# Decoder layer on one core: query parts in two buffers, key rows fetched through two engines' queues, last writes awaited one program later

## The chip, the cores and the metric

The kernel runs on one core of a Trainium2 chip. The core has five instruction streams that run side by side and meet only at semaphores: TensorE (PE in the profile, its weight loads PEld), VectorE (DVE), ScalarE (ACT), GpSimd (POOL) and SyncE (SP). In this kernel SP issues nearly all DMA transfers. The metric is the device time of one execution in microseconds (us).

## The reference

One decoder layer over x, 2048 tokens of 256 numbers, with a context of 1601 rows of 256:

```
x = x + attn(layernorm(x))              # gated linear attention, 16 heads
x = x + xattn(layernorm(x), ctx, ctx)   # 16 heads of 16, bias on q, k, v, o
x = x + ffn(layernorm(x))               # 16 experts, the best 4 per token

# the middle line, which the change touches:
Q = (query @ W_q.T + b_q)   K = (key @ W_k.T + b_k)   V = (value @ W_v.T + b_v)
scores = einsum('bhqd,bhkd->bhqk', Q, K) / sqrt(16)
out = einsum('bhqk,bhkd->bhqd', softmax(scores), V) @ W_o.T + b_o
```

## The kernel before, in words

The kernel is written as programs that follow each other. In a program each engine has its own list of instructions; between two programs all engines meet at a barrier, so the next one starts when the slowest engine has reached the end of its list. Four programs follow each other:

1. Linear attention (to 249 us of the profiled execution). Its side work is the cross-attention's keys: every key is split into three bfloat16 parts whose sum is nearly the float32 value, and written to DRAM (`k_parts`, semaphore `k_out`).
2. Preparation of the cross-attention (lines 780 to 1004; 249 to 343 us). The change lies here. The 2048 queries are worked through in four blocks b of 512 (`NB`, `BLK`).
3. A fallback that all engines skip when a bound on the scores allows it (`If` on `exact`).
4. Cross-attention, routing and experts (346 us to the end). PE computes scores for one group of heads after another; ACT takes the exponential (line 1323); PE weights the values. The first scores wait for the key rows in the tile `arena` (`k_row`) and for the first block's query rows in the tile `q_room` (`s_qop`).

Program 2 does for every block: PE takes mean and variance (lines 953, 959), DVE centres and normalises (876, 884), PE multiplies by W_q (968), ACT adds the bias and writes `qq` (847). DVE then splits `qq` into three bfloat16 parts in the tile `qp`: `first_parts` writes part 0 (line 890) and the rest (893), `other_parts` writes parts 1 and 2 (897, 899). SP writes the three parts to DRAM (`q_parts`, line 810). From the query's length ACT makes a shift for the exponent (856, 858), which SP writes too (812). In between PE and DVE make the value tiles (984, 911). DVE's list is written out by hand: the parts of block b-1 are made inside the turn of block b.

There is one `qp`. So `first_parts(b)` waits until the parts of block b-1 have left for DRAM (`s_qout`), and everything behind it in DVE's list waits too.

SP's list in program 2: one load of a bias, then six transfers that copy the key parts from DRAM into 6 times 16 partitions of `arena` (line 804, `k_row`) and a row of constants (805); then for each block the three part writes and the shift write. After block 2 it waits for what it has written so far and issues 24 loads of query rows of block 0 (line 767) and 4 of their shifts (772), in four groups of 7, then the writes of block 3. It ends with two waits:

```
sp.wait_ge(s_mout, 16 * NB)
sp.wait_ge(s_qout, 16 * 3 * NB)
```

so that program 2 ends only when all parts and shifts are in DRAM. A wait is in the engine's list: what stands behind it on that engine doesn't start.

Of the kernel before, what the change touches and what calls it, by code (L numbers as in the profile page):

```python
# [7 lines left out]
ALU = mybir.AluOpType  # L8
ACT = mybir.ActivationFunctionType
F32 = mybir.dt.float32  # L10
BF16 = mybir.dt.bfloat16
# [4 lines left out]
P = 128  # L16
N = 2048
D = 256
KD = D // P
H = 16  # L20
HD = D // H
BLK = 512
NB = N // BLK
# [4 lines left out]
KEYS = 1601  # L28
# [49 lines left out]
def decoder_layer(nc, d):  # L78


    with ExitStack() as ctx:
# [3 lines left out]
        def sem(name):  # L85
            return ctx.enter_context(nc.semaphore(name))
# [44 lines left out]
        Q_PART, K_PART = (0, 0, 1, 1, 0, 2), (0, 1, 0, 1, 2, 0)  # L131
# [647 lines left out]
        with ExitStack() as st, nc.Block() as block:  # L779
            def sbk(name, shape, dt=F32):  # L780
                return st.enter_context(nc.sbuf_tensor(name, shape, dt))
# [2 lines left out]
            q_bias = sbk("q_bias", [P, KD])  # L784
            qq = sbk("qq", [P, KD, BLK])
            q_sq = sbk("q_sq", [P, KD, BLK])
            qp = sbk("qp", [P, 3, KD, BLK], BF16)
            q_len = sbk("q_len", [H, NB, BLK])
            shift = sbk("shift", [H, NB, BLK], BF16)
            b_top = sbk("b_top", [H, NB])  # L790
# [2 lines left out]
            k_row, vps, v_in, v_set, ld_bv = (sem("k_" + n) for n in ("row", "vps", "v_in", "v_set", "ld_bv"))  # L793
            s_mean, s_cent, s_sq, s_var, s_lnv, s_rstd, s_xn = (sem("q_" + n) for n in ("mean", "cent", "sq", "var", "lnv", "rstd", "xn"))
            s_bias, s_qps, s_qq, s_qp0, s_qr0, s_qp1, s_qp2 = (sem("q_" + n) for n in ("bias", "qps", "qq", "qp0", "qr0", "qp1", "qp2"))
            s_qsq, s_qlp, s_qlen, s_btop, s_lnb, s_shift, s_bmax, s_few, s_flag, s_qout, s_mout = (sem("q_" + n) for n in (
                "qsq", "qlp", "qlen", "btop", "lnb", "shift", "bmax", "few", "flag", "qout", "mout"))

            @block.sync
            def _(sp):  # L800
                sp.dma_start(x_bv[:], d["x_bv"].partition_broadcast(P)).then_inc(ld_bv, 16)
                sp.wait_ge(k_out, 16 + 16 * 3 * NB)
                for r, n in enumerate(K_PART):
                    sp.dma_start(k_op[r * HD:(r + 1) * HD], k_dram[n].rearrange("(h j) n -> j h n", j=HD)[:, :, 0:KEYS]).then_inc(k_row, 16)
                sp.dma_start(k_op[SHIFT:SHIFT + 1], n_dram[0:H * KEYS].rearrange("(o h n) -> o h n", o=1, h=H)).then_inc(k_row, 16)
                for b in range(NB):
                    sp.wait_ge(s_qp1, b + 1)
                    sp.wait_ge(s_qp2, b + 1)
                    for n in range(3):
                        sp.dma_start(q_dram[n].rearrange("(t p) n -> p t n", p=P)[:, :, b * BLK:(b + 1) * BLK], qp[:, n]).then_inc(s_qout, 16)  # L810
                    sp.wait_ge(s_shift, b + 1)
                    sp.dma_start(m_dram[b], shift[:, b, :]).then_inc(s_mout, 16)
                    if b == 2:
                        sp.wait_ge(s_qout, 16 * 3 * 3)
                        sp.wait_ge(s_mout, 16 * 3)
                        for g in range(4):
                            load_query_parts(sp, 0, g)
                            load_query_shifts(sp, 0, g, s_qop[g])
                sp.wait_ge(s_mout, 16 * NB)
                sp.wait_ge(s_qout, 16 * 3 * NB)  # L820

            @block.gpsimd
            def _(pool):
# [2 lines left out]
            @block.scalar  # L826
            def _(act):
                def squares(b):
                    act.wait_ge(s_cent, b + 1)
                    if b > 0:  # L830
                        act.wait_ge(s_var, b)
                    act.activation(sq[:], cent[:], ACT.Square).then_inc(s_sq, 1)

                def deviations(b):
                    act.wait_ge(s_var, b + 1)
                    act.activation(lnv[:], psum[:, 0, :], ACT.Ln, bias=eps_ln[:, 0:1]).then_inc(s_lnv, 1)
                    act.wait_ge(s_lnv, b + 1)
                    if b > 0:
                        act.wait_ge(s_xn, b)
                    act.activation(rstd[:], lnv[:], ACT.Exp, scale=-0.5).then_inc(s_rstd, 1)  # L840

                def queries(b):
                    for t in range(KD):
                        act.wait_ge(s_qps, KD * b + t + 1)
                        if b > 0 and t == 0:
                            act.wait_ge(s_qp2, b)
                        act.activation(qq[:, t, :], psum[:, 2 + t, :], ACT.Identity, bias=q_bias[:, t:t + 1],
                                       scale=float(HD) ** -0.5).then_inc(s_qq, 1)
                    act.wait_ge(s_qq, KD * b + KD)
                    if b > 0:  # L850
                        act.wait_ge(s_qlp, b)
                    act.activation(q_sq[:], qq[:], ACT.Square).then_inc(s_qsq, 1)

                def shifts(b):
                    act.wait_ge(s_btop, b + 1)
                    act.activation(q_len[:, b, :], q_len[:, b, :], ACT.Ln).then_inc(s_lnb, 1)
                    act.wait_ge(s_lnb, b + 1)
                    act.activation(shift[:, b, :], q_len[:, b, :], ACT.Exp, scale=0.5).then_inc(s_shift, 1)

                act.wait_ge(s_bias, 1)  # L860
                squares(0)
                deviations(0)
                for b in range(NB):
                    queries(b)
                    if b + 1 < NB:
                        squares(b + 1)
                        deviations(b + 1)
                    if b > 0:
                        shifts(b - 1)
                shifts(NB - 1)  # L870

            @block.vector
            def _(dve):
# [11 lines left out]

                def first_parts(b):
                    dve.wait_ge(s_qq, KD * b + KD)
                    if b > 0:
                        dve.wait_ge(s_qout, 48 * b)
                    dve.tensor_copy(qp[:, 0], qq[:]).then_inc(s_qp0, 1)  # L890
                    dve.wait_ge(s_qp0, b + 1)
                    dve.wait_ge(s_qsq, b + 1)
                    dve.tensor_tensor(qq[:], qq[:], qp[:, 0], ALU.subtract).then_inc(s_qr0, 1)

                def other_parts(b):
                    dve.wait_ge(s_qr0, b + 1)
                    dve.tensor_copy(qp[:, 1], qq[:]).then_inc(s_qp1, 1)
                    dve.wait_ge(s_qp1, b + 1)
                    dve.tensor_tensor(qp[:, 2], qq[:], qp[:, 1], ALU.subtract).then_inc(s_qp2, 1)

                def bounds(b):
                    dve.wait_ge(s_qlp, b + 1)
# [98 lines left out]
                pe.matmul(psum[0:1, 7, 0:1], b_low[:], ones[0:H, 0:1], start=True, stop=True).then_inc(s_few, 1)  # L1001


        with ExitStack() as st, nc.Block() as block:  # L1004
            q_all = st.enter_context(nc.sbuf_tensor("q_all", [P, H, BLK], BF16))
            mx = st.enter_context(nc.sbuf_tensor("mx", [P, NC, H], F32))
# [3 lines left out]
            @block.sync  # L1010
            def _(sp):
                with sp.If(sp.value_load(exact[0:1, 0:1], min_val=0, max_val=1)):
                    with sp.Fori(0, NB) as i:
                        sp.wait_ge(x_ms, H * NC * i)
                        for r, n in enumerate(Q_PART):
                            sp.dma_start(q_all[r * HD:(r + 1) * HD], q_dram[n].rearrange("(h j) n -> j h n", j=HD)[:, :, bass.ds(i * BLK, BLK)]).then_inc(x_q, 16)
                        sp.wait_ge(x_mn, i + 1)
                        sp.dma_start(m_dram[bass.ds(i, 1)].rearrange("o h n -> (o h) n"), mx_t[:]).then_inc(x_out, 16)
                    sp.wait_ge(x_out, 16 * NB)
                    for g in range(4):  # L1020
                        load_query_shifts(sp, 0, g, x_out)
                    sp.wait_ge(x_out, 16 * NB + 16 * 4)
# [61 lines left out]
        with ExitStack() as st:  # L1084
# [88 lines left out]

            @block.sync
            def _(sp):
                sp.dma_start(keys[:], d["f_keys"]).then_inc(l_r, 16)
                sp.dma_start(rw[:], d["f_rw"]).then_inc(l_r, 16)
                sp.dma_start(rb[:], d["f_rb"].partition_broadcast(P)).then_inc(l_r, 16)
# [123 lines left out]
            def _(act):  # L1302
# [10 lines left out]
                def steps(i, first):  # L1313
                    for n in range(GR):
                        for e in range(2):
                            step = GR * i + n
                            p = 2 * step + e
                            act.wait_ge(s_sc, p + 1)
                            if step >= 3:
                                act.wait_ge(s_pv, step - 2)  # L1320
                            rows = min(P, KEYS - (n % KT) * P)
                            b = 2 * (p % 3)
                            act.activation(pr[0:rows, step % 3, 2 * e:2 * e + 2, :], psum[0:rows, b:b + 2, :], ACT.Exp).then_inc(s_ex, 1)  # L1323
                        if n == 21 and not first:
                            deviations(i - 1)
                        if n == 43 and not first:
                            weights(i - 1)

                steps(0, True)
                for i in range(1, NB):  # L1330
                    steps(i, False)
# [497 lines left out]
```

## Time and profile before

| | |
|---|---|
| median of 3 runs | 1444.9 us (1444.0 to 1445.47) |
| the profiled execution, its own time | 1439.44 us |
| span of its trace | 1437.5 us |
| PE busy | 1294.6 us, 90% |
| ACT busy | 692.2 us, 48% |
| DVE busy | 448.4 us, 31% |
| POOL busy | 393.4 us, 27% |
| slices of 35.9 us with the lowest PE busy share | the 8th and 9th (252 to 323 us), 5 tenths |

A busy share is a mean over the whole span. PE is busy nine tenths of the time overall, but in program 2 it is the waits between engines and transfers that set the end. Times in the trace are counted from the start of the span. A row such as `[15.01 <-DMA q_parts<-qp]` says that the engine stood idle 15.01 us before the instruction, and what it was that ended the wait. The rows of SP are DMA issues: the time in them is that of the issuing, not of the transfer.

### The profile page before, as it was taken

The numbers are of one execution on the slowest core, as the hardware profiler recorded it, in microseconds if no ns is written. First come the engines' busy times: TensorE is split into PE (matmuls) and PEld (weight loads), VectorE is DVE, ScalarE is ACT, GpSimd is POOL, SyncE is SP. The second block draws the span as 40 slices with busy tenths as digits, with TensorE's granted clock in tenths as the row PEclk, the third lists the DMA queues.
The fourth block names the chain that finished last, engine by engine and source line by source line (L and its number), as shares of the span: only waits on it lengthen the run. The fifth ranks groups of instructions, "written<-read, shape, count | busy, mean of one in ns | idle before, by whom it ended". The sixth has DMA issues, their size and how long they took to land.

```text
span 1437.5 us, 30064 instructions
## 1 busy us (share of the span) xinstructions
PE 1294.6 (90%) x10944; PEld 855.1 (59%) x10944; DVE 448.4 (31%) x812; ACT 692.2 (48%) x1246; POOL 393.4 (27%) x401
## 2 busy tenths in 40 slices
PE   6899998755999999999997349999999999999995
PEld 2365455321333343343342249999999999999995
DVE  2577776442132332332243501111111111111110
ACT  3524542324999998988894013333333333333331
POOL 2231340000000104104114433333333333343331
PEclk9999999977999999999998569999999999999998
DMA  6000000933000100100004047365722542436223
GB/s 222 18 2 19 19 13 11 114 74 104 15 22 13 38 27 13 36 30 13 2 31 177 29 141 273 83 208 150 260 66 36 182 122 36 122 68 212 36 34 76
DMA packets 46736, 113.15 MB, mean 79 GB/s; under 512 B 9185, under 2 KB 32305, under 8 KB 39329
## 3 DMA queue, kind: packets, MB, share of 16 engines
q1 hardware_dynamic: 28290, 87.05, 19.1%
q0 software_dynamic: 18368, 24.98, 9.0%
q8 instruction: 58, 0.95, 0.3%
q14 instruction: 20, 0.16, 0.0%
HBM read 204.50 MB, written 23.07 MB: 158 GB/s over the span
## 4 chain that ended last, share of the span: by engine, by line
PE 70%; POOL 1%; DVE 1%; issue 1%; ACT 1%; DMA 1%; POOLq 0%; DVEq 0%; ACTq 0%
PE psum L1747 20%; PE psum L1755 19%; PE psum L1609 13%; PE psum L1598 12%; PE psum L1623 1%; PE psum L1738 1%; POOL slot_rows L1262 1%; ACT pr L1323 1%; PE psum L1666 1%; PE psum L1640 1%; PE psum L1629 0%; PE psum L1635 0%; PE psum L1667 0%; DMA y_rows<-q_room,idx 0%; DVE rden L1359 0%
## 5 line engine op out<-in xcount | busy, mean ns | idle before, releaser
L1323 ACT ACTIVATE pr<-psum 128x1024 f32<-128x1024 f32 (+1 forms) x416 | 384.6, 1060 | 51.5 <-PE psum L1598 51.4
L1339 ACT ACTIVATE q_room<-psum,arena 128x128 f32<-128x128 f32 x632 | 180.7, 368 | 425.1 <-PE psum L1747 425.1
L1747 PEld LDWEIGHTS psum<-q_room,arena 128*128 128x128 f32 x2528 | 296.6, 193 | 5.8 <-DVE q_room L1556 1.0
L1747 PE MATMUL psum<-q_room,arena 128*128 128x128 f32 x2528 | 297.3, 276 | 1.2 <-DVE q_room L1556 1.2
L1755 PE MATMUL psum<-arena,q_room 128*128 128x256 f32 x1264 | 285.7, 379 | 0.0
L1755 PEld LDWEIGHTS psum<-arena,q_room 128*128 128x128 f32 x1264 | 234.1, 190 | 28.6
L1598 PE MATMUL psum<-q_room,arena 97*32 97x512 bf16 (+1 forms) x3264 | 223.0, 383 | 16.4 <-PEq L1004 16.4
L1609 PE MATMUL psum<-pr,v_pad 128*32 128x512 f32 (+1 forms) x1664 | 223.5, 604 | 2.4 <-ACT pr L1323 1.6
L1282 POOL DMA_INDIRECT y_rows<-q_room,idx x79 | 126.3, 1599 | 300.4 <-DVE q_room L1565 259.6
L1598 PEld LDWEIGHTS psum<-q_room,arena 97*32 97x32 bf16 (+1 forms) x3264 | 95.2, 97 | 178.3 <-issue 133.8
L1563 DVE TENSOR_TENSOR yb<-psum,arena 128x256 f32<-128x256 f32 x79 | 33.5, 425 | 251.9 <-PE psum L1755 251.9
L1556 DVE COPY q_room<-psum 128x256 f32<-128x256 f32 x79 | 33.6, 425 | 240.0 <-PE psum L1738 240.0
L1274 POOL DMA_INDIRECT q_room<-xn_rows,idx x79 | 79.0, 1001 | 63.5 <-POOL idx L1270 62.0
L1262 POOL DMA_INDIRECT slot_rows<-entry,slot_i x64 | 63.9, 999 | 108.8 <-DVE slot_i L1469 90.5
L1609 PEld LDWEIGHTS psum<-pr,v_pad 128*32 128x32 f32 (+1 forms) x1664 | 37.5, 108 | 77.6 <-ACT pr L1323 71.2
L1242 POOL COPY ctx_t<-x_t 128x1024 f32 x4 | 4.1, 1037 | 228.2 <-DVE x_t L1376 228.2
L1738 PE MATMUL psum<-const,q_room 128*128 128x128 f32 x158 | 30.4, 275 | 34.0 <-DMA q_room<-xn_rows,idx 34.0
L1270 POOL COPY idx<-slots 128x1 uint32 x79 | 57.9, 733 | 4.8 <-issue 4.8
L236 POOL TENSOR_TENSOR kf<-ek,rope 128x512 f32<-128x512 f32 x16 | 20.3, 1271 | 126.1 <-ACT ek L302 126.1
L1359 DVE RECIPROCAL rden<-rden 128x512 f32<-128x512 f32 x16 | 53.7, 3353 | 0.6
L1353 DVE COPY osb<-psum 128x512 f32<-128x512 f32 x16 | 11.1, 692 | 104.1 <-PE psum L1609 104.1
L463 DVE TENSOR_TENSOR am<-psum,const 128x1024 f32<-128x1024 f32 x32 | 37.7, 1219 | 9.5 <-PE psum L623 9.5
(216 smaller groups left out, 1070.2 us busy)
## 6 DMA issues: line engine op xcount, KB each, us to landing
arena<-in_f_w_dram SPq DMA_DIRECT2D x81, 1028.0 KB
arena<-in_f_w_dram SPq DMA_DIRECT2D x81, 1024.0 KB
q_room<-q_parts SPq DMA_DIRECT2D x96, 64.0 KB
arena<-k_parts SPq DMA_DIRECT2D x6, 800.5 KB
q_parts<-qp SPq DMA_DIRECT2D x12, 256.0 KB, 2.6
k_parts<-kp SPq DMA_DIRECT2D x12, 208.0 KB, 2.3
y_rows<-ctx_t POOLq DMA_DIRECT2D x4, 512.0 KB, 3.4
xn_rows<-ctx_t POOLq DMA_DIRECT2D x4, 512.0 KB, 3.3
```

What stands on the lines that cost most here:

```text
L1262: pool.indirect_dma_start(out=slot_rows, out_offset=bass.IndirectOffsetOnAxis(ap=slot_i[:, c, k:k + 1].bitcast(U32), axis=0), in_=entry[:, ...
L1270: pool.tensor_copy(idx[:, a:a + 1], slots[:, bass.ds(at, 1)].bitcast(U32)).then_inc(s_idx, 1)
L1274: pool.indirect_dma_start(out=xg[:, a % 4], out_offset=None, in_=xn_rows, in_offset=bass.IndirectOffsetOnAxis(ap=idx[:, a:a + 1], axis=0)) ...
L1282: pool.indirect_dma_start(out=y_rows, out_offset=bass.IndirectOffsetOnAxis(ap=idx[:, a:a + 1], axis=0), in_=yt[:, a % 2], in_offset=None, ...
L1323: act.activation(pr[0:rows, step % 3, 2 * e:2 * e + 2, :], psum[0:rows, b:b + 2, :], ACT.Exp).then_inc(s_ex, 1)
L1339: act.activation(hid[:, a, f, :], psum[:, 2 * a + b, (f % 4) * P:(f % 4 + 1) * P], ACT.Gelu, bias=w1[:, a, KD * F + f:KD * F + f + 1]).the ...
L1359: dve.reciprocal(rden[:], rden[:]).then_inc(s_rd, 1)
L1598: mm = pe.matmul(psum[r:r + part, 2 * (p % 3) + j, :], k_op[0:SHIFT + 1, h, kt * P + r:kt * P + r + part], q_op[0:SHIFT + 1, h, :], start= ...
L1609: mm = pe.matmul(psum[32 * j:32 * j + 32, 6, :], v_pad[0:rows, kt, 4 * g + j, :], pr[0:rows, (GR * i + n) % 3, j, :], start=kt == 0, stop= ...
L1738: mm = pe.transpose(psum[:, 6 + s % 2, k * P:(k + 1) * P], xg[:, s, k * P:(k + 1) * P], ident)
L1747: mm = pe.matmul(psum[:, 2 * a + b, (f % 4) * P:(f % 4 + 1) * P], w1[:, a, k * F + f * P:k * F + (f + 1) * P], xgt[:, a, k, :], start=k == ...
L1755: mm = pe.matmul(psum[:, 4 + a, 0:D], hid[:, a, f, :], w2[:, a, f, :], start=f == 0, stop=f == FF - 1)
```

## The change

It does three things. First, `qp` gets a second buffer: block b uses buffer b modulo 2, each with a semaphore of its own, and `first_parts(b)` waits for the writes of block b-2 instead of b-1. Second, of the seven transfers into `arena` three stay in SP's list and four move to the head of ACT's list. Third, SP issues the loads of query rows of block 0 after block 1 instead of after block 2, and the two waits at the end of its list go to program 4 (`queries_out`), where they stand ahead of SP's first load and of ACT's first exponential, and into the skipped fallback.

```diff
-            qp = sbk("qp", [P, 3, KD, BLK], BF16)
+            qp = sbk("qp", [P, 2, 3, KD, BLK], BF16)
...
+            s_qout = [sem("q_qout_%d" % n) for n in range(2)]
+
+            def load_key_parts(engine, r):
+                engine.dma_start(k_op[r * HD:(r + 1) * HD], k_dram[K_PART[r]].rearrange("(h j) n -> j h n", j=HD)[:, :, 0:KEYS]).then_inc(k_row, 16)
 
             @block.sync
             def _(sp):
                 sp.dma_start(x_bv[:], d["x_bv"].partition_broadcast(P)).then_inc(ld_bv, 16)
                 sp.wait_ge(k_out, 16 + 16 * 3 * NB)
-                for r, n in enumerate(K_PART):
-                    sp.dma_start(k_op[r * HD:(r + 1) * HD], k_dram[n].rearrange("(h j) n -> j h n", j=HD)[:, :, 0:KEYS]).then_inc(k_row, 16)
-                sp.dma_start(k_op[SHIFT:SHIFT + 1], n_dram[0:H * KEYS].rearrange("(o h n) -> o h n", o=1, h=H)).then_inc(k_row, 16)
+                for r in (0, 1, 2):
+                    load_key_parts(sp, r)
                 for b in range(NB):
                     sp.wait_ge(s_qp1, b + 1)
                     sp.wait_ge(s_qp2, b + 1)
                     for n in range(3):
-                        sp.dma_start(q_dram[n].rearrange("(t p) n -> p t n", p=P)[:, :, b * BLK:(b + 1) * BLK], qp[:, n]).then_inc(s_qout, 16)
+                        sp.dma_start(q_dram[n].rearrange("(t p) n -> p t n", p=P)[:, :, b * BLK:(b + 1) * BLK], qp[:, b % 2, n]).then_inc(s_qout[b % 2], 16)
                     sp.wait_ge(s_shift, b + 1)
                     sp.dma_start(m_dram[b], shift[:, b, :]).then_inc(s_mout, 16)
-                    if b == 2:
-                        sp.wait_ge(s_qout, 16 * 3 * 3)
-                        sp.wait_ge(s_mout, 16 * 3)
+                    if b == 1:
+                        sp.wait_ge(s_qout[0], 16 * 3)
+                        sp.wait_ge(s_mout, 16 * 2)
                         for g in range(4):
                             load_query_parts(sp, 0, g)
                             load_query_shifts(sp, 0, g, s_qop[g])
-                sp.wait_ge(s_mout, 16 * NB)
-                sp.wait_ge(s_qout, 16 * 3 * NB)
...
+                act.wait_ge(k_out, 16 + 16 * 3 * NB)
+                for r in (3, 4, 5):
+                    load_key_parts(act, r)
+                act.dma_start(k_op[SHIFT:SHIFT + 1], n_dram[0:H * KEYS].rearrange("(o h n) -> o h n", o=1, h=H)).then_inc(k_row, 16)
                 act.wait_ge(s_bias, 1)
                 squares(0)
...
                 def first_parts(b):
                     dve.wait_ge(s_qq, KD * b + KD)
-                    if b > 0:
-                        dve.wait_ge(s_qout, 48 * b)
-                    dve.tensor_copy(qp[:, 0], qq[:]).then_inc(s_qp0, 1)
+                    if b > 1:
+                        dve.wait_ge(s_qout[b % 2], 48 * (b // 2))
+                    dve.tensor_copy(qp[:, b % 2, 0], qq[:]).then_inc(s_qp0, 1)
...
+        def queries_out(engine):
+            engine.wait_ge(s_qout[0], 16 * 3 * (NB // 2))
+            engine.wait_ge(s_qout[1], 16 * 3 * (NB // 2))
+            engine.wait_ge(s_mout, 16 * NB)
+
...
             @block.sync
             def _(sp):
+                queries_out(sp)
                 sp.dma_start(keys[:], d["f_keys"]).then_inc(l_r, 16)
...
+                queries_out(act)
                 steps(0, True)
```

DVE's and PE's lists keep their order; only their waits change. SP's list changes in program 2. These are its rows in the kernel before, from the load of the key rows to the end of the program (`arena` is the key tile, `q_parts` and `shifts` are in DRAM, `q_room` is the query tile; what follows "x" is how often the row comes in a run):

```order
L804 DMA arena<-k_parts 16x16x1601 [waits k_out]
L804 DMA arena<-k_parts 16x16x1601 x5
L805 DMA arena<-minus_ones 1x25616
...
L810 DMA q_parts<-qp 128x2x512 [waits q_qp2,q_qp1]
L810 DMA q_parts<-qp 128x2x512 x2
L812 DMA shifts<-shift 16x512 [waits q_shift]
L767 DMA q_room<-q_parts 16x4x512 [waits q_mout,q_qout]
...
L812 DMA shifts<-shift 16x512 [waits q_shift]
L779 UNCONDITIONAL_BRANCH [waits q_qout,q_mout]
```

And these are the rows of the changed kernel at the same place; left out are the writes of blocks 0 and 1 and all query loads but the first:

```order
L801 DMA arena<-k_parts 16x16x1601 [waits k_out]
L801 DMA arena<-k_parts 16x16x1601 x2
...
L767 DMA q_room<-q_parts 16x4x512 [waits q_mout,q_qout_0]
...
L813 DMA q_parts<-qp 128x2x512 [waits q_qp2,q_qp1]
L813 DMA q_parts<-qp 128x2x512 x2
L815 DMA shifts<-shift 16x512 [waits q_shift]
L813 DMA q_parts<-qp 128x2x512 [waits q_qp2,q_qp1]
L813 DMA q_parts<-qp 128x2x512 x2
L815 DMA shifts<-shift 16x512 [waits q_shift]
L779 UNCONDITIONAL_BRANCH
```

Three key rows are left at the head, two blocks' writes (before: one) follow the query loads, and the branch that ends the program waits for nothing. ACT's list at the start of program 2, in the changed kernel:

```order
L801 DMA arena<-k_parts 16x16x1601 [waits k_out]
L801 DMA arena<-k_parts 16x16x1601 x2
L864 DMA arena<-minus_ones 1x25616
L833 ACTIVATE sq<-cent 128x1024 [waits q_cent,q_bias]
L837 ACTIVATE lnv<-psum,eps_ln 128x512 [waits q_var]
```

The first three rows are new; what came first before was the row of `sq`.

## Rows read from the trace of the kernel before

**Rows 1.** The chain of waits, 240 to 360 us (start, us, what).

```profile
345.82 3.54 PE psum L1598 x32
```

**Rows 2.** Waits, 225 to 350 us (total us, times, longest us).

```profile
PE psum L1598 <- PEq L1004: 16.4, 1, 16.4
...
DVE qp L890 <- DMA q_parts<-qp: 15.0, 1, 15.0
```

**Rows 3.** Timeline of DVE, program 2 (start, us, instruction, idle before).

```profile
272.33 0.68 DVE L890 CAST qp<-qq 128x1024 bf16<-128x1024 f32 x1
...
284.96 0.49 DVE L911 TENSOR_TENSOR v_pad<-psum,x_bv 128x128 f32<-128x128 f32 x2 [1.98 <-PE psum L984]
300.46 0.69 DVE L890 CAST qp<-qq 128x1024 bf16<-128x1024 f32 x1 [15.01 <-DMA q_parts<-qp]
...
314.83 0.68 DVE L890 CAST qp<-qq 128x1024 bf16<-128x1024 f32 x1
...
331.80 1.23 DVE L899 TENSOR_TENSOR qp<-qq,qp 128x1024 bf16<-128x1024 f32 x1
...
333.34 0.14 DVE L944 TENSOR_SCALAR exact<-psum 1x1 int32<-1x1 f32 x1
```

**Rows 4.** Timeline of SP's DMA issues, 279 to 342 us.

```profile
279.55 1.42 SPq L810 DMA_DIRECT2D q_parts<-qp  x3
289.23 0.34 SPq L812 DMA_DIRECT2D shifts<-shift  x1
...
325.62 0.33 SPq L812 DMA_DIRECT2D shifts<-shift  x1
327.11 2.70 SPq L767 DMA_DIRECT2D q_room<-q_parts  x6
...
339.58 1.46 SPq L810 DMA_DIRECT2D q_parts<-qp  x3
341.08 0.50 SPq L812 DMA_DIRECT2D shifts<-shift  x1
```

**Rows 5.** Waits of SP's queue, 225 to 350 us.

```profile
SPq L820 <- DMA q_parts<-qp: 1.8, 1, 1.8
```

**Rows 6.** Windows: length, engines' busy us, PE clock, DMA share, GB/s.

```profile
6.00:18.00 12.00, 8.54 (x12) 3.48 (x13) 2.19 (x2) 2.37 (x3) 0.00 (x0) 0.86 1.00 402
...
253.00:293.00 40.00, 29.00 (x76) 13.76 (x76) 15.60 (x27) 13.02 (x17) 1.52 (x1) 0.93 1.04 112
294.00:299.00 5.00, 0.00 (x0) 0.00 (x0) 0.00 (x0) 0.00 (x0) 0.00 (x0) 0.50 0.77 185
```

**Rows 7.** Timelines of SP's queue and of ACT, 213 to 256 us.

```profile
213.40 1.42 SPq L228 DMA_DIRECT2D k_parts<-kp  x3
248.87 0.35 SPq L801 DMA_DIRECT2D x_bv<-in_x_bv_dram  x1
249.26 3.68 SPq L804 DMA_DIRECT2D arena<-k_parts  x6
...
255.91 1.06 ACT L832 ACTIVATE sq<-cent 128x1024 f32<-128x1024 f32 x1 [13.09 <-DVE cent L876]
```

**Rows 8.** DMA issues by tile: count, KB each, median us to landing.

```profile
arena<-k_parts SPq DMA_DIRECT2D x6, 800.5 KB
q_parts<-qp SPq DMA_DIRECT2D x12, 256.0 KB, 2.6
k_parts<-kp SPq DMA_DIRECT2D x12, 208.0 KB, 2.3
```

**Rows 9.** Issues that touch `q_parts`: ns min/median/max, first and last start.

```profile
L767 SPq DMA_DIRECT2D q_room<-q_parts x96: 312/374/1732, 327.1 to 662.3; - x96
```

**Rows 10.** Timeline at the start of program 4, 345 to 358 us.

```profile
346.92 11.23 ACT L1323 ACTIVATE pr<-psum 128x1024 f32<-128x1024 f32 x12 [16.80 <-PE psum L1598]
...
350.55 0.18 DVE L1502 TENSOR_TENSOR ksq<-keys 128x32 f32<-128x32 f32 x1
...
357.36 0.62 PE L1680 MATMUL psum<-ksq,ones 128*128 128x16 f32 x4
```

More of the change, by code:

```diff
@@ L795, in decoder_layer @@
             s_bias, s_qps, s_qq, s_qp0, s_qr0, s_qp1, s_qp2 = (sem("q_" + n) for n in ("bias", "qps", "qq", "qp0", "qr0", "qp1", "qp2"))
-            s_qsq, s_qlp, s_qlen, s_btop, s_lnb, s_shift, s_bmax, s_few, s_flag, s_qout, s_mout = (sem("q_" + n) for n in (
-                "qsq", "qlp", "qlen", "btop", "lnb", "shift", "bmax", "few", "flag", "qout", "mout"))
+            s_qsq, s_qlp, s_qlen, s_btop, s_lnb, s_shift, s_bmax, s_few, s_flag, s_mout = (sem("q_" + n) for n in (
+                "qsq", "qlp", "qlen", "btop", "lnb", "shift", "bmax", "few", "flag", "mout"))
+            s_qout = [sem("q_qout_%d" % n) for n in range(2)]
+            def load_key_parts(engine, r):
+                engine.dma_start(k_op[r * HD:(r + 1) * HD], k_dram[K_PART[r]].rearrange("(h j) n -> j h n", j=HD)[:, :, 0:KEYS]).then_inc(k_row, 16)
             @block.sync
@@ L887, in first_parts @@
                     dve.wait_ge(s_qq, KD * b + KD)
-                    if b > 0:
-                        dve.wait_ge(s_qout, 48 * b)
-                    dve.tensor_copy(qp[:, 0], qq[:]).then_inc(s_qp0, 1)
+                    if b > 1:
+                        dve.wait_ge(s_qout[b % 2], 48 * (b // 2))
+                    dve.tensor_copy(qp[:, b % 2, 0], qq[:]).then_inc(s_qp0, 1)
                     dve.wait_ge(s_qp0, b + 1)
                     dve.wait_ge(s_qsq, b + 1)
-                    dve.tensor_tensor(qq[:], qq[:], qp[:, 0], ALU.subtract).then_inc(s_qr0, 1)
+                    dve.tensor_tensor(qq[:], qq[:], qp[:, b % 2, 0], ALU.subtract).then_inc(s_qr0, 1)
                 def other_parts(b):
                     dve.wait_ge(s_qr0, b + 1)
-                    dve.tensor_copy(qp[:, 1], qq[:]).then_inc(s_qp1, 1)
+                    dve.tensor_copy(qp[:, b % 2, 1], qq[:]).then_inc(s_qp1, 1)
                     dve.wait_ge(s_qp1, b + 1)
-                    dve.tensor_tensor(qp[:, 2], qq[:], qp[:, 1], ALU.subtract).then_inc(s_qp2, 1)
+                    dve.tensor_tensor(qp[:, b % 2, 2], qq[:], qp[:, b % 2, 1], ALU.subtract).then_inc(s_qp2, 1)
                 def bounds(b):
@@ L1012, in _ @@
                 with sp.If(sp.value_load(exact[0:1, 0:1], min_val=0, max_val=1)):
+                    queries_out(sp)
+                    for g in range(4):
+                        sp.wait_ge(s_qop[g], 16 * (NPR + 1))
                     with sp.Fori(0, NB) as i:
@@ L1175, in _ @@
             def _(sp):
+                queries_out(sp)
                 sp.dma_start(keys[:], d["f_keys"]).then_inc(l_r, 16)
```

## The prediction

> **What bounds the kernel now.** I read the chain of waits first. From 345.82 us, the first score matmul of program 4 [rows 1], it runs almost only through PE to the end of the span (70% of it is PE). Program 4 is a long piece paced by its own matmuls; nothing in it changes but two waits at its head. So the question is when it starts: each microsecond by which that matmul comes earlier shortens the run by one, and nothing else in the change can.
>
> Then the waits of program 2. Two matter [rows 2]: DVE stands 15.0 us before one `qp` copy, for the write of the last parts to DRAM; and PE stands 16.4 us before the first score, for the barrier, so for another engine's list. DVE's timeline says which copy: the second (block 1), ready at 285.45 (284.96 + 0.49) and begun at 300.46 [rows 3]. SP's timeline says why: the parts of block 0 were issued at 279.55 [rows 4], 30 us behind the key rows [rows 7], and from 253 to 293 us the transfer engines are taken throughout (share 1.04) at 112 GB/s; only then do the parts move, at 185 GB/s until 299 [rows 6]. At the end, DVE's last work is done at 333.48 (333.34 + 0.14) [rows 3], but SP issues query loads from 327.11 to 339.5, then block 3's parts, until 341.58 (341.08 + 0.50) [rows 4], and waits 1.8 us more for them to land [rows 5]. 345.82 - 341.58 - 1.8 = 2.4 us remain for barriers and the skipped program.
>
> **1. Two buffers.** `first_parts(1)` waits for no transfer any more. Without the stall a block takes 13.1 us (285.45 - 272.33), so `first_parts(2)` comes at about 298.5 where it was at 314.83 [rows 3]: 16.3 us earlier. This is more than the 15.0 us of idle time, since PE's granted clock had fallen to 0.50 of its 2.4 GHz in the stall [rows 6]. Copies, subtractions and writes stay as many as before; the second buffer costs space and no time.
>
> The stall could go to block 2, which needs the buffer of block 0. Those parts landed at about 300.4 before; if nothing moved faster, `first_parts(2)` would stand 1.9 us from 298.5. If the key rows end a few microseconds earlier, it does not stand at all: block 0's parts need only the 2.6 us of an undisturbed write from 279.55 on [rows 8]. Block 3 needs block 1's buffer at about 312; those parts are issued at 292.6, so they have 19 us.
>
> **2. Key rows through two queues.** Six transfers of 800.5 KB [rows 8] at 112 GB/s explain the 44 us up to 294. With 128 partitions as destination, the same engines at share 1.00 moved 402 GB/s [rows 6]; here, with 16, they are as taken and move a quarter. So their packets wait for something else than the engines' own rate, and two transfers to different partitions could overlap. The bounds from these rows are 112 GB/s (ends at 294, no gain) and 402 GB/s (some 12 us, ends at 263). I take a clear speed-up: the destinations of the two queues never coincide. The Trainium skill (SBUF — State Buffer, Door 1: The DMA port swizzle) says that 16 partitions reach 4 of 16 ports, at about 109 GB/s; the 112 of rows 6 agree, and since by its table rows 0 and 3, 1 and 4, 2 and 5 use different ports, an estimate from it is twice the rate, with the end near 272. For the sum the end matters only up to about 293.
>
> ACT's cost: its wait for `k_out` is over at once, as the last key parts were issued at 213.40 and take 2.3 us to land [rows 7, 8]. Four issues on ACT are not in the trace. SP's six took 3.68 us [rows 7], 0.6 each; the longest like it took 1.73 us [rows 9]. That makes 2.4 to 6.9 us, and what hides it is ACT's wait for `cent`: the program starts at 248.87 and its first square at 255.91 [rows 7], so 7.0 us are free. I take nothing; behind `sq` stands the whole chain of block 0, so each microsecond above 7.0 would cost one.
>
> **3. Query loads after block 1, waits moved.** SP's list sets the end, so I follow it. Shift 0 was issued at 289.23 [rows 4] without a stall ahead of it; shift 1 follows one block later, at 302.3. It hangs on the deviations of block 3, not on `first_parts(2)`. SP then waits for it to land: 1.5 us before (327.11 - 325.62), so to 303.8. The 28 loads take 12.4 us, 327.11 to 339.5 [rows 4], so to 316.2. Queued behind them are block 2's parts, ready since 305.5, but nobody reuses their buffer: no cost. They and their shift take 1.9 us, to 318.1. Block 3's last part was ready at 333.03 (331.80 + 1.23) [rows 3], now at 316.7, so its issues follow at once, 1.46 + 0.50 [rows 4], to 320.1. DVE is done at 333.48 - 16.3 = 317.2. SP ends last, by 3 us, and waits for nothing. With the 2.4 us of barriers the first score is at **322.5**.
>
> The waits reappear in program 4. The last writes issued by 320.1 land by about 322.2 (2.6 us after issue [rows 8]). SP meets them at 322.3 and its first loads may slip by some tenths; their first user on PE's path ran 6.8 us after its data (350.55 to 357.36) [rows 10]. ACT's first exponential comes 1.1 us after the first score (346.92 - 345.82) [rows 10], at 323.6. Both are covered. A landing 2 us later than I think would cost PE about 0.7 us. The query rows' loads are issued by 316.2, 6 us ahead of use.
>
> **The sum.** 345.82 - 322.5 = 23.3 us: 16.3 from the stall and 7.0 from SP's tail. The profiled execution took 1439.44 us, 1.94 more than its span of 1437.5; less 23.3 is 1416.1. The median of the timed runs is 5.5 us above the profiled one, and I keep that distance: 1444.9 - 23.3 = **1421.6 us**, 1.6% faster.
>
> **Rivals.**
>
> *A: the second queue moves nothing faster.* For it: the transfer engines' share is already 1.04 [rows 6]. Against it: the same share carried 402 GB/s. Then `first_parts(2)` stands 1.9 us, block 3's parts are ready at 318.6 instead of 316.7, and SP, ready at 318.1, waits 0.5 us: 1422.1 us. The Trainium skill (DMA: Bandwidth & Descriptors, Rules for kernel authors) says just this, that spreading transfers over issuing engines gives no bandwidth, since all run on the same 16 engines and interleave. Chance 0.3, inside my range, because the second buffer already hides what it would cost.
>
> *B: the tail doesn't shrink.* Something besides SP holds the barrier some 12.3 us (345.82 - 333.48) after DVE's last work. For it: PE's 16.4 us of idle time name only the barrier [rows 2]. Against: SP's issues fill nearly all of it [rows 4]. Then only 16.3 us are gained: 1428.6 us. Chance 0.06.
>
> *C: the two streams disturb each other, and the key rows come later than now; slower than before.* Every transfer engine then alternates between two destinations. Each microsecond by which block 0's parts land after 300.4 pushes `first_parts(2)`, the landing of shift 1 and so the query loads by the same. With parts landing at L, shift 1 is in DRAM at about L + 5 (block 1's 768 KB at 185 GB/s take 4.2), the loads end at L + 17.4, SP at L + 21.3, the first score at L + 23.7. That is 345.8 at L = 322, so it decides from a fetch of 66 us instead of 44, or 75 GB/s instead of 112. At 60 GB/s (82 us) the score comes 16 us late: 1461 us. Nothing in the profile speaks for less than 112. Chance 0.04 for slower, 0.03 for a loss that only eats the gain up.
>
> *D: a moved wait bites*: the last writes land late and ACT's first exponential, with all behind it, slips by 2 to 4 us: 1425 us. Chance 0.07.
>
> **How the numbers follow.** Forecast 0.5 and A 0.3 lie between 1420 and 1423. If SP's list were shorter than I think, DVE's end (317.2 + 2.4 = 319.6) would bound the gain at 26.2: 1418.7. Runs of before spread by 1.5 us. So the low end is 1418; the high end takes in D and reaches to just short of B: 1427.5. Slower than before is C; no change needs C with about the full gain lost. This kernel's runs tell a difference from about 0.2% (2.9 us) on: faster 0.93, same 0.03, slower 0.04.
>
> **What would show it.** Right: DVE's `qp` copies about 13.1 us apart with no wait for `q_parts`; the transfer share back near nothing well ahead of 290; the last SP issue of program 2 near 320; the first score near 322.5; everything behind it in step with before. Wrong in step 1: a wait of some microseconds at the third `qp` copy. Wrong in step 2: 112 GB/s until 294 (A) or longer (C), or `sq` of block 0 later than 255.91. Wrong in step 3: the first score more than 3 us behind SP's last issue, or a wait for `q_parts` or `shifts` ahead of the first exponential.

## The result, and the profile after

| | before | after |
|---|---|---|
| median of the timed runs | 1444.45 us (4 runs) | 1420.46 us (4 runs, 1419.66 to 1422.15) |
| ratio | | 0.9839, 95% interval 0.9821 to 0.9857 |
| span of the profiled execution | 1437.5 us | 1418.2 us |
| first score matmul of program 4 | 345.82 us [rows 1] | 324.24 us |
| SP's first issue of program 2 | 248.87 us [rows 7] | 249.86 us |
| length of program 2, the difference of the two | 96.95 us | 74.38 us |

The change makes the kernel 1.6% faster; 1421.6 us were predicted. The medians differ by 24.0 us, and program 2 is 22.6 us shorter. The two profiled spans differ by less, 19.3 us, because the rest happened to be slower in the profiled execution of after: program 1, which has the same code, by 1.0 us (249.86 - 248.87), and the stretch from the first score to the end by 2.3 us (1418.2 - 324.24 = 1093.96, before 1091.68). Over all the profiled executions below the start of program 2 lies anywhere from 248.9 to 253.7 us and the last stretch takes 1091.3 to 1094.1 us, with no relation to the edits (the last section shows what part of it is). The timed runs of the kernel before spread more widely: the 26 that were taken beside the changed kernel and the experiments lie from 1439.71 to 1447.72 us. Inside program 2 the same work repeats better: DVE's first `qp` copy starts 23.41 to 23.60 us after SP's first issue in all ten kernels. So I compare the kernels by the length of program 2, and quote the timed ratio beside it.

The chain of waits, which began program 4 at 345.82 before [rows 1], in the changed kernel:

```profile
324.24 3.60 PE psum L1613 x24
```

The waits of 225 to 330 us. The 15.0 us for `q_parts` of [rows 2] are gone from the list, and what is left before the first score is 9.7 us; DVE stands 5.6 us at the barrier:

```profile
PE psum L1613 <- PEq L1014: 9.7, 1, 9.7
...
DVE ctx_t L1510 <- PEq L1014: 5.6, 1, 5.6
```

DVE's timeline, to be laid beside [rows 3]: the four first copies, 13.0, 13.0 and 14.9 us apart, none with idle time behind a transfer; before the fourth, DVE's wait for PE's lengths; then block 3's last part and the flag `exact`:

```profile
273.31 0.68 DVE L895 CAST qp<-qq 128x1024 bf16<-128x1024 f32 x1
...
286.35 0.68 DVE L895 CAST qp<-qq 128x1024 bf16<-128x1024 f32 x1
...
299.38 0.68 DVE L895 CAST qp<-qq 128x1024 bf16<-128x1024 f32 x1
...
312.54 0.74 DVE L908 TENSOR_SCALAR q_len<-psum,k_len 16x512 f32<-16x512 f32 x1 [5.23 <-PE psum L981]
...
314.28 0.69 DVE L895 CAST qp<-qq 128x1024 bf16<-128x1024 f32 x1
...
317.00 1.23 DVE L904 TENSOR_TENSOR qp<-qq,qp 128x1024 bf16<-128x1024 f32 x1
318.14 0.48 DVE L916 TENSOR_TENSOR v_pad<-psum,x_bv 65x128 f32<-65x128 f32 x2
318.54 0.13 DVE L949 TENSOR_SCALAR exact<-psum 1x1 int32<-1x1 f32 x1
```

SP's issues from the first of program 2 on, beside [rows 4]. The query loads begin at 304.74, 1.5 us after the shift of block 1, and the last issue ends at 321.66; the first score comes 2.6 us later:

```profile
249.86 0.35 SPq L805 DMA_DIRECT2D x_bv<-in_x_bv_dram  x1
...
280.52 4.83 SPq L813 DMA_DIRECT2D q_parts<-qp  x3
290.21 0.34 SPq L815 DMA_DIRECT2D shifts<-shift  x1
293.56 1.43 SPq L813 DMA_DIRECT2D q_parts<-qp  x3
303.25 0.34 SPq L815 DMA_DIRECT2D shifts<-shift  x1
304.74 2.70 SPq L767 DMA_DIRECT2D q_room<-q_parts  x6
...
317.30 1.47 SPq L813 DMA_DIRECT2D q_parts<-qp  x3
318.81 0.49 SPq L815 DMA_DIRECT2D shifts<-shift  x1
319.40 1.65 SPq L813 DMA_DIRECT2D q_parts<-qp  x3
321.09 0.57 SPq L815 DMA_DIRECT2D shifts<-shift  x1
```

The windows of the key transfers, beside the 112 GB/s of [rows 6] (the last two columns are the transfer engines' share and GB/s):

```profile
256.00:260.00 4.00, 1.99 (x3) 0.95 (x4) 1.30 (x3) 1.06 (x1) 0.00 (x0) 0.75 1.05 113
260.00:265.00 5.00, 4.03 (x13) 2.30 (x12) 1.93 (x5) 1.32 (x2) 0.00 (x0) 0.86 1.01 148
265.00:270.00 5.00, 4.85 (x13) 1.87 (x12) 0.29 (x2) 2.43 (x3) 0.00 (x0) 1.00 1.04 199
270.00:275.00 5.00, 5.00 (x15) 2.37 (x16) 3.09 (x5) 1.43 (x2) 0.00 (x0) 1.00 1.03 195
...
280.00:285.00 5.00, 4.75 (x12) 1.45 (x11) 2.46 (x6) 3.33 (x4) 0.00 (x0) 1.00 0.93 106
```

The queues' own account says why the rate is not even (packets, MB, share of the engines' time; q10 is ACT's queue, q1 SP's; first 255 to 258 us, then 266 to 272, then 279 to 282):

```profile
q10 hardware_dynamic: 102, 0.33, 103.2%
q1 hardware_dynamic: 5, 0.00, 0.2%
...
q10 hardware_dynamic: 195, 0.57, 52.1%
q1 hardware_dynamic: 193, 0.57, 51.3%
...
q1 hardware_dynamic: 95, 0.30, 95.7%
q10 hardware_dynamic: 11, 0.02, 4.9%
```

At first only ACT's queue moves; then both, 95 GB/s each; ACT's is done near 279, and SP's three rows end alone near 285. So the two queues together are nearly twice as fast as one, but only for some 17 us, from 262 us on. From 258 to 262 us both move already (0.21 and 0.26 MB) and are together no faster than one; why is open.

### The profile page after: what moved, and what is told of

Same layout as the page of the kernel before. It is cut to its first block, busy times and chain, and to the rows that moved or that the text cites. A ratio compares the mean times of both kernels' runs of the same rounds, so it can differ in the third digit from the quotient of the medians.

```text
span 1418.2 us, 30064 instructions
## 1 busy us (share of the span) xinstructions
PE 1294.9 (91%) x10944; PEld 854.1 (60%) x10944; DVE 448.5 (32%) x812; ACT 692.2 (49%) x1246; POOL 393.3 (28%) x401
## 4 chain that ended last, share of the span: by engine, by line
PE 71%; POOL 1%; DVE 1%; issue 1%; ACT 1%; DMA 1%; POOLq 0%; DVEq 0%; ACTq 0%
PE psum L1762 20%; PE psum L1770 19%; PE psum L1624 14%; PE psum L1613 13%; PE psum L1638 1%; PE psum L1753 1%; POOL slot_rows L1276 1%; ACT pr L1337 1%; PE psum L1681 1%; PE psum L1655 1%; PE psum L1644 0%; PE psum L1650 0%; PE psum L1682 0%; DMA y_rows<-q_room,idx 0%; DVE rden L1374 0%
```

## The experiments

All lengths of program 2 are SP's first issue to first score in the profiled execution. The "changed kernel" is that of the prediction.

| kernel | length of program 2, us | against before 96.95 | ratio of times to before, 95% interval |
|---|---|---|---|
| changed kernel | 324.24 - 249.86 = 74.38 | -22.6 | 0.9839 (0.9821 to 0.9857) |
| buffers alone | 331.28 - 249.59 = 81.69 | -15.3 | 0.9906 (0.9879 to 0.9933) |
| queues alone | 337.48 - 250.90 = 86.58 | -10.4 | 0.9908 (0.9879 to 0.9936) |
| loads and waits alone | 346.23 - 249.78 = 96.45 | -0.5 | 1.0016 (0.9996 to 1.0037) |
| changed, one queue | 328.08 - 253.72 = 74.36 | -22.6 | 0.9851 (0.9823 to 0.9879) |
| changed, other sharing of rows | 327.31 - 252.08 = 75.23 | -21.7 | one run, 1421.57 us |
| changed, later groups | 324.77 - 251.77 = 73.00 | -24.0 | 0.9821 (0.9801 to 0.9841) |
| changed, waits kept | 329.39 - 253.25 = 76.14 | -20.8 | 0.9846 (0.9827 to 0.9865) |
| later groups and parts first | 318.31 - 250.20 = 68.11 | -28.8 | 0.9803 (0.9787 to 0.9820) |

**Each part alone.** The first takes only the second buffer from the change:

```diff
 # the kernel before, with
+ qp = sbk("qp", [P, 2, 3, KD, BLK], BF16)      and s_qout in two
+ if b > 1: dve.wait_ge(s_qout[b % 2], 48 * (b // 2))
```

> The kernel before with two query-part buffers and nothing else. My theory: the key rows still end near 294 us, block 0's parts land near 300, so the second qp copy no longer waits and the third waits about 2 us; the query loads still come after block 2 and the closing waits stay, so the first score comes near 331.4 instead of 345.8: 14.4 us gained, about 1430 us. Rival, the stall only moves on to the third copy at full length: no gain, about 1444 us.

Measured: 1430.08 us, and the first score at 331.28. DVE's wait for `q_parts` is now at the third copy:

```profile
DVE qp L896 <- DMA q_parts<-qp: 1.7, 1, 1.7
```

This is the working of the prediction almost to the number (15.3 us gained in program 2, 13.2 in the timed medians, 14.4 expected), and the rival falls: the stall doesn't move on, as block 1's own work covers what is left of the key rows.

The second takes only the two queues:

```diff
 # the kernel before, with
+ for r in (0, 1, 2): load_key_parts(sp, r)
+ act.wait_ge(k_out, ...); for r in (3, 4, 5): load_key_parts(act, r)   # and the row of constants
```

> The kernel before with the key rows through two queues and nothing else (one buffer, loads after block 2, closing waits kept). My theory: the key rows end by about 286 us as in the changed kernel, block 0's parts land near 288, the second qp copy waits 2 to 3 us instead of 15: about 13 us gained, near 1431.5 us, so each of the two edits alone removes most of the same stall. Rival, a second queue moves nothing faster (the prediction's A): the copy waits 15 us as before, about 1444 us.

Measured: 1430.3 us. DVE's timeline at the second copy:

```profile
291.55 0.69 DVE L896 CAST qp<-qq 128x1024 bf16<-128x1024 f32 x1 [4.08 <-DMA q_parts<-qp]
```

4.1 us of wait instead of 15.0, since the key rows ahead of block 0's parts end earlier. A second queue alone is worth 10.4 us in program 2, less than the 13 that I expected; its rival, no gain, falls. The timed ratio is the same as with the buffers alone: the timed runs can't tell the two apart, the lengths of program 2 can. Each of the two edits removes most of the same stall.

The third takes only the early query loads and the moved waits:

```diff
 # the kernel before, with
- if b == 2:
+ if b == 1:  # waits for two blocks' parts and shifts, then the 28 loads
- sp.wait_ge(s_mout, 16 * NB); sp.wait_ge(s_qout, 16 * 3 * NB)
+ queries_out(sp), queries_out(act) in program 4
```

> The kernel before with the query loads after block 1 and the closing waits in program 4, but one buffer and one queue. My theory: block 2's part writes now stand behind 28 loads in SP's list, and with one buffer the copy of block 3 waits for them to about 336.7 instead of starting at 329.1; the first score comes near 345: gain 0.8 us, about 1443.7 us. Rival, the tail's 7.0 us are independent of the buffers: about 1437.5 us.

Measured: 1446.48 us (10 runs), no gain in time (1.0016, with 1 in the interval); program 2 is 0.5 us shorter. The rival, 7.0 us whatever the buffers, falls. SP's and DVE's timelines:

```profile
333.44 0.28 SPq L772 DMA_DIRECT2D q_room<-shifts  x1
333.82 1.46 SPq L810 DMA_DIRECT2D q_parts<-qp  x3
...
337.68 0.69 DVE L888 CAST qp<-qq 128x1024 bf16<-128x1024 f32 x1 [7.72 <-DMA q_parts<-qp]
```

Block 2's parts stand behind the 28 loads in SP's list until 333.82, and with one buffer the copy of block 3 waits 7.7 us for them. The edit takes its 7 us with one hand and loses them with the other: with one buffer it gains nothing. (One buffer together with two queues and this edit was not run.)

**The second queue taken back.**

```diff
 # the changed kernel, with
- for r in (0, 1, 2): load_key_parts(sp, r)      # and (3, 4, 5) on ACT
+ for r in range(NPR): load_key_parts(sp, r)
```

> The changed kernel with all seven key transfers back in SP's list. My theory: key rows end near 294, the third qp copy waits about 2 us for block 0's parts, SP's list still sets the end: 0.5 us slower than the changed kernel, about 1421 us. Rival, the second queue carries a real part of the gain: the copy waits more than 5 us and the time is 1425 us or more.

Measured: 1423.13 us with program 2 at 74.36 us, equal to the changed kernel's 74.38 (and the intervals of the two ratios overlap). The key transfers move 112 GB/s again, and the third copy waits:

```profile
305.20 0.69 DVE L892 CAST qp<-qq 128x1024 bf16<-128x1024 f32 x1 [1.92 <-DMA q_parts<-qp]
```

1.9 us, as the prediction has it for its rival A, and they cost nothing that shows. The rival of this run, a second queue that carries a real part of the gain, falls. Beside the kernel with the buffers alone this one differs only by the tail, the early loads and the moved waits: with two buffers the tail is worth 81.69 - 74.36 = 7.3 us, where 7.0 were forecast.

**Why two queues are faster.**

```diff
 # the changed kernel, with
- SP: for r in (0, 1, 2)      ACT: for r in (3, 4, 5)
+ SP: for r in (0, 1, 4)      ACT: for r in (5, 2, 3)
```

> The changed kernel with the six key transfers shared out differently: SP takes 0, 1, 4 and ACT 5, 2, 3, so that SP's transfer 0 runs beside ACT's 2 (partitions 0 to 15 and 32 to 47) and 1 beside 3 (16 to 31 and 48 to 63) for most of their time. Theory of the destination, from the Trainium skill's port table, by which these pairs share their ports: while such a pair runs the two queues move 112 GB/s together, and the last key row ends near 293 us instead of 285.5. Rival, two queues move more because more is in flight, whatever the destination: 195 GB/s together as in the changed kernel, and the end stays near 285.5. The run's time is the same by both within 0.5 us (about 1421 us), since the second buffer covers it.

Measured: the windows of this kernel,

```profile
266.00:268.00 2.00, 1.43 (x4) 0.72 (x5) 1.30 (x5) 0.00 (x0) 0.00 (x0) 1.00 1.03 106
268.00:270.00 2.00, 2.00 (x6) 0.91 (x5) 0.00 (x0) 0.69 (x1) 0.00 (x0) 1.00 1.09 112
...
282.00:284.00 2.00, 2.00 (x6) 0.86 (x5) 1.46 (x5) 1.24 (x2) 0.00 (x0) 1.00 0.99 102
```

and its two queues from 266 to 270 us:

```profile
q10 hardware_dynamic: 71, 0.23, 55.3%
q1 hardware_dynamic: 65, 0.21, 50.5%
```

Both queues are at work, each with about half of the engines' time as in the changed kernel, but move 0.44 MB in 4 us together where the changed kernel's moved 1.14 MB in 6: 110 against 190 GB/s. The key rows end near 298 (start of the program at 252.08), which is 46 us after that start where one queue took 45 (294 - 248.87), and the third copy waits 3.0 us. So more in flight is not enough for more speed, and the rival falls; which rows run side by side decides. This is what the port rule of the Trainium skill says (SBUF — State Buffer, Door 1: The DMA port swizzle), by which partitions 0 to 15 share their ports with 32 to 47, and 16 to 31 with 48 to 63. One thing differs besides the destinations: the pairs of this run also read the same part of the keys from DRAM (key rows 0 and 2 both part 0, key rows 1 and 3 both part 1). Against that as the cause speaks that key rows 2 and 5 of the changed kernel both read part 0 too, and from 277 us on, when by the bytes of their queues these two ran for some 1.5 us, the rate was 173 to 215 GB/s. No run changed the destination alone. The rule on issuing engines (DMA: Bandwidth & Descriptors, Rules for kernel authors: spreading transfers over them gives no bandwidth) holds for this sharing of the rows and not for that of the changed kernel.

**The tail.**

```diff
 # the changed kernel, with
+ sp.wait_ge(s_mout, 16 * NB); sp.wait_ge(s_qout[0], ...); sp.wait_ge(s_qout[1], ...)   # end of program 2
- queries_out(sp); queries_out(act)                                                    # in program 4, and in the skipped fallback
```

> The changed kernel with the two closing waits back at the end of SP's list in program 2. My theory: SP waits about 1.8 us for the last writes to land, so the first score comes 1.8 us later: about 1422.3 us. Rival, the same landing is waited for at the head of program 4 anyway: no difference.

Measured: program 2 is 1.8 us longer (76.14 against 74.38); in the timed runs, 1420.83 us, the difference is too small to tell. SP's waits name it:

```profile
SPq L824 <- DMA q_parts<-qp: 1.9, 1, 1.9
```

In the changed kernel SP's waits have no line for `queries_out` at all: the landing is over before SP's list of program 4 begins. The rival falls in the trace.

```diff
 # the changed kernel, with
- for g in range(4):              # after block 1, in program 2
-     load_query_parts(sp, 0, g); load_query_shifts(sp, 0, g, s_qop[g])
+ load_query_parts(sp, 0, 0); load_query_shifts(sp, 0, 0, s_qop[0])
+ for g in range(1, 4): ...       # in program 4, behind SP's constants
```

> The changed kernel, but only the first group's 7 query loads stay in program 2; the other 21 are issued by SP in program 4 behind its constants. My theory: SP then has time to spare until block 3's parts are ready (318.2), issues them by 320.3 and the first score comes at 322.8 instead of 324.2: 1.4 us gained, about 1419 us. Rival, the list of SP is not what holds the end: no gain. Other rival, the later loads make PE wait at the second group of heads: slower than the changed kernel.

Measured: 1417.74 us, program 2 at 73.00 us, 1.4 us shorter, as expected; the intervals of the timed ratios overlap. SP now waits for block 3's parts, not they for SP: they are ready at 320.14 and their issue begins at 320.21. Neither rival shows: the first score did move, and from the first score to the end it takes 1091.8 us (1091.7 in the kernel before), so the later loads hold nothing up.

```diff
 # that kernel, with, in DVE's list,
- bounds(NB - 1); b_all; b_low; first_parts(NB - 1); other_parts(NB - 1); values(KT - 1)
+ first_parts(NB - 1); other_parts(NB - 1); bounds(NB - 1); b_all; b_low; values(KT - 1)
```

The kernel that its expectation starts from is the one just shown, with the later groups.

> The kernel of the run before the last (only the first group's loads in program 2) and, in DVE's list, block 3's parts ahead of its bounds, where DVE stood 5.2 us for PE's lengths. My theory: block 3's parts are ready near 313, its shift near 315.7 and SP is done near 316.2, so the first score comes near 318.7 instead of 324.2: 5.5 us gained on the changed kernel, about 1415 us, 2.0% below the kernel before. Rival, the barrier is then held by another list (DVE's last values or ACT's last shift): first score above 321.

Measured: 1414.52 us (1413.56 to 1415.24), 2.0% below the kernel before; program 2 takes 68.11 us, 6.3 less than in the changed kernel. ACT's last shift, SP's issues of block 3 and the first score in this kernel's timelines and chain:

```profile
315.01 0.63 ACT L858 ACTIVATE shift<-q_len 16x512 bf16<-16x512 f32 x1
...
312.71 1.43 SPq L813 DMA_DIRECT2D q_parts<-qp  x3
315.67 0.33 SPq L815 DMA_DIRECT2D shifts<-shift  x1
...
318.31 3.60 PE psum L1614 x24
```

The first score stands 2.3 us behind SP's last issue (316.00), which is still the last thing in program 2. But that issue no longer waits for SP's own list: SP stands 1.5 us for ACT's last shift, ready at 315.64, so now the path through DVE's bounds and ACT sets the end. The rival's number, above 321, did not come; its mechanism did in part, since SP's end hangs on ACT's last shift. DVE's wait for PE's lengths is 0.2 us, 5.2 in the changed kernel. This is the fastest of the kernels.

## Why the prediction was right, step by step

**Step 1, two buffers: right.** From the start of program 2 the third copy came 16.4 us earlier (314.83 - 248.87 = 65.96 before, 299.38 - 249.86 = 49.52 after); 16.3 were forecast. No wait took the stall's place, and the first three copies are 13.0 us apart, 13.1 forecast.

**Step 2, key rows through two queues: the direction right, the size off, and of no weight for the sum.** I took "a clear speed-up", with an end near 272 from an estimate of twice the rate throughout. The rate did nearly double, but only from 262 us until ACT's queue was done near 279; the last row ended near 285. Rival A, that nothing moves faster, was wrong about the rate, and the time it gave, 0.5 us above the forecast, fits the kernel with one queue, which can't be told from the changed one. ACT's four issues ran from 249.87 to 252.37, 2.5 us against the 2.4 to 6.9 that I had set as bounds, and the first square still stood 13.09 us before it began, as in [rows 7]:

```profile
249.87 1.70 ACTq L801 DMA_DIRECT2D arena<-k_parts  x3
...
251.59 0.78 ACTq L864 DMA_DIRECT2D arena<-minus_ones  x1
...
256.91 1.06 ACT L833 ACTIVATE sq<-cent 128x1024 f32<-128x1024 f32 x1 [13.09 <-DVE cent L881]
```

**Step 3, SP's tail: right, 0.7 us short.** With the 1.0 us by which program 2 began later, the forecast reads: shift 1 at 303.3 (measured 303.25), loads from 304.8 (304.74) to 317.2 (317.2), SP's last issue done at 321.1 (321.66), first score at 323.5 (324.24). Of the difference 0.6 us arose in SP's own issues: block 2's parts and shift were out at 319.30 (318.81 + 0.49) instead of 319.1, and block 3's took 2.3 us (319.40 to 321.66) instead of 2.0. The barriers took 2.6 us instead of 2.4. Block 3's parts were ready at 318.23 (317.00 + 1.23) and not at 317.7, but SP came to them only at 319.40, so that cost nothing. The moved waits cost nothing; the run that keeps them shows the 1.8 us that they cost at the old place.

**The sum: right.** 22.6 us in program 2 against 23.3. That its two terms could simply be added is true only in the order in which I took them: 15.3 for the buffers alone, 0.5 for the tail alone, 22.6 for the two together (the kernel with one queue). The prediction took the second buffer for granted where it noted that nobody reuses block 2's buffer, and didn't say that the tail would be worth nothing without it.

That the time came within 1.1 us of the forecast is in part luck. The profiled execution was forecast at 1416.1 and took 1420.12: 0.7 us are program 2, 1.0 program 1 and 2.3 the last stretch, which I had taken as unchanged. It came out all the same because the 5.5 us between profiled and timed, which I kept, go back to a quick profiled execution of the kernel before (its 1439.44 us lie below all 26 timed ones); after the change they are 0.3 us. And "0.2%", the difference that I said the runs could tell, came from three runs 1.5 us apart; over 26 the kernel before spreads by 8.0 us. So the 24.0 us between the medians don't tell more than the 22.6 us of program 2.

**Rivals B, C and D** did not occur: the tail shrank, the key transfers didn't get slower than one queue's 110 GB/s or so in either sharing of the rows, and ACT's first exponential came 1.2 us after the first score, 1.1 before.

## What to carry to other kernels

Two edits that attack one stall don't add up, and an edit that only reorders a queue may need another one to be worth anything: test each alone and leave each out once (the second buffer and the early loads were not left out singly here), since the sum alone would have credited the second queue with a gain that it doesn't have here. Where a transfer has few partitions as its destination and moves little at a transfer engines' share near 1, look at which partitions run at the same time before adding queues. An engine's list that ends a program is worth following instruction by instruction to its end: what stands in it without being needed yet can go behind the barrier.

## What the runs showed of the hardware that I had not expected

- Issuing three part writes on SP took 1.42 us with one queue [rows 4], but 4.83 in the changed kernel, at 280.52, while SP's queue still had key rows and ACT's had next to nothing left (0.02 MB from 279 to 282 us). It repeats in the other kernels with this sharing of the rows (5.68 with the queues alone, 5.66 with the waits kept, 5.12 in the fastest). With the other sharing the first three took 1.42 us, both queues loaded, and the next three 4.96, at 295.77, ACT's queue empty. So the number of loaded queues doesn't decide it. It cost nothing here, as SP had 4.9 us to spare (285.35 to 290.21); the cause stays open.
- ACT's queue, whose key rows were issued at 249.87, ran alone until about 258 although SP's were issued from 250.25 on: from 255 to 258 us SP's queue moved 0.00 MB. Ahead of its key rows SP has the load of a bias to 128 partitions, which took 7.0 us to land instead of 4.6; whether that is the cause is open.
- At the start of program 4 PE ran at half its clock (0.50, 1.2 GHz) for longer than before, although it had stood for 9.7 us and not for 16.4: a window of the kernel before, 2.2 to 4.2 us after its first score, then the windows of the changed kernel,

```profile
348.00:350.00 2.00, 2.00 (x24) 0.67 (x20) 0.00 (x0) 2.00 (x3) 0.00 (x0) 0.71 0.30 56
...
324.24:326.00 1.76, 1.76 (x20) 0.77 (x24) 0.98 (x3) 0.59 (x1) 0.00 (x0) 0.50 0.10 19
326.00:328.00 2.00, 2.00 (x24) 0.72 (x20) 0.00 (x0) 2.00 (x3) 0.00 (x0) 0.50 0.24 39
328.00:330.00 2.00, 2.00 (x20) 0.56 (x16) 0.57 (x4) 1.18 (x2) 0.00 (x0) 0.59 0.16 56
330.00:332.00 2.00, 2.00 (x36) 0.74 (x28) 0.00 (x0) 1.86 (x3) 0.00 (x0) 1.00 0.63 225
```

  show full clock from about 329.6, 5.4 us after the first score, before about 3.3. It costs some 1.0 of the 2.3 us by which the last stretch was longer: the first matmul on `ksq` comes 12.55 us after the first score (336.79) instead of 11.54 (357.36). Neither the edit nor the idle time orders it: full clock came 3.5 us after the first score behind 17.0 us of idle PE (queues alone), 5.3 behind 17.5 (buffers alone), and 4.9 behind 3.4 (the fastest). What decides it is open.
